# A decoder layer on one core: what is done on either side of its two stage seams

## The chip, the core and the metric

The kernel runs on one core of a Trainium2 chip. Five engines work in parallel, each in its own instruction stream: TensorE (PE, matmuls and transposes), VectorE (DVE), ScalarE (ACT), GpSimd (POOL) and SyncE (SP), whose queue issues all the DMA transfers here. The streams are written by hand, and one engine waits for another at a semaphore. The metric is the device time of one execution in microseconds (us); less is better.

## What is computed

x is 16 batches of 224 tokens with 512 features in float32, the context 16 batches of 750 tokens.

```python
x = x + _L0_attn_ref(_layernorm(x), w_qkv, w_out)        # 16 heads of 32, rotary, causal
x = x + _L0_xattn_ref(_layernorm(x), ctx_1024, Wq, Wk, Wv) # one head of 512, softmax over 750
x = x + _L0_ffn_ref(_layernorm(x), w_gate, w_up, w_down)   # inner size 2048
# in the ffn: weights rounded to -1, 0, 1 times mean|w|; activations rounded to int8 per token
```

## The kernel before

Three functions run one after the other: `self_attention` (stage 1), `cross_attention` (stage 2) and `feed_forward` (stage 3). Each opens its own SBUF buffers, PSUM banks, semaphores and an `nc.Block()` with a program for each engine; at the end of a block all engines meet at a barrier, and only then does any of them begin the next block. Before the barrier SP waits until its last stores have landed. Intermediate results x1 and x2 go through DRAM, since batches of 224 tokens become tiles of 128 rows in stage 3.

Stages 1 and 2 loop over the 16 batches, B = 16. Each engine's `body(b)` does the work for batch b that is due "here" (`here`), the projections of the next one (`ahead`), and the rest of the last one (`before`), so that PE always has matmuls between two steps of a softmax. `body` is called for b = -1 to 16; the middle calls are a hardware loop.

In stage 1 `body(b)` has four slots, s = 0 to 3, one for each group of four heads. A slot on PE is: `half_scores` (into the PSUM tensor `scores`), a quarter of the next batch's projections, `turn_probs` of the group before (12 transposes, in four lots), `attend` of that group. Between scores and transposes the group passes DVE (`maxima`), ACT (`exponentials`, four heads), DVE (`reciprocal_sums`) and POOL (`normalise`). The out projection of the batch before, `project_out`, runs in slot 1. In the last batch, b = 15, there is no next batch to project. There `fold_query_key(m)` makes the four chunks of the matrix Wq^T Wk for stage 2, two in slot 2 and two in slot 3: 4 matmuls each into `work` banks, then `folded_high` (ACT) and `folded_low` (DVE). The weights Wq and Wk go to the buffers `w_raw`, in which the feed-forward weights pass piece by piece through all batches to sum their magnitudes (`magnitudes` on ACT, three activations for a piece; piece b in body b, and in body 14, slot 3, also piece 15). `stack` re-arranges queries and keys by 16 small DMAs for each pair of groups. `body(16)` is the tail: the last group's transposes and `attend`, then the out projection of batch 15.

In stage 2 PE does for batch b `scores(b)` (48 matmuls), `turn_y(b + 1)`, `project_out(b - 1)`, `turn_probs(b)`, `project_query(b + 1)` (48 matmuls), `attend(b)` (72). The context arrives twice, as rows and transposed (`ctx_raw`, `ctx_t_raw`); ACT and DVE split each in a high and a low part. DVE also turns one piece of feed-forward weights per batch into signs (`ternary`), and SP stores them to `w_ternary` in DRAM.

Stage 3 loops over 28 tiles. Its gate and up weights, 4 MB, and down weights, 2 MB, are read from `w_ternary` once at its start. Before the first matmul of a tile stand on DVE: statistics, normalisation, the largest value, scales; on ACT rounding; on DVE the cast to int8; on PE two transposes; on ACT a copy.

## Time and profile before

| | us |
|---|---|
| median of 3 runs | 1439.17 (1438.36 to 1445.07) |
| the profiled execution, its own time | 1437.95 |
| its span, first to last instruction | 1436.2 |
| PE busy | 1367.4 (95%) |
| DVE, ACT, POOL busy | 1019.1, 816.8, 500.5 |
| stage 1 ends, first PE work of stage 2 | 607.4, 612.16 |
| stage 2 ends, first gate matmul of stage 3 | 1100.1, 1112.59 |

The profile is one execution. A timeline row gives an instruction's start and length and, in brackets, how long its engine stood idle before it and for whom. PE's granted clock has two levels, 2.4 GHz (1.00 in the rows) and 1.2 GHz (0.50).

### The profile page before, as it was taken

The numbers are of one execution on the slowest core, as the hardware profiler recorded it, in microseconds if no ns is written. First come the engines' busy times: TensorE is split into PE (matmuls) and PEld (weight loads), VectorE is DVE, ScalarE is ACT, GpSimd is POOL, SyncE is SP. The second block draws the span as 40 slices with busy tenths as digits, with TensorE's granted clock in tenths as the row PEclk, the third lists the DMA queues.
The fourth block names the chain that finished last, engine by engine and source line by source line (L and its number), as shares of the span: only waits on it lengthen the run. The fifth ranks groups of instructions, "written<-read, shape, count | busy, mean of one in ns | idle before, by whom it ended". The sixth has DMA issues, their size and how long they took to land. (4 is left out here: it accounts for less than half of the span.)

```text
span 1436.2 us, 30068 instructions
## 1 busy us (share of the span) xinstructions
PE 1367.4 (95%) x9746; PEld 1085.5 (76%) x9786; DVE 1019.1 (71%) x2975; ACT 816.8 (57%) x2099; POOL 500.5 (35%) x802
## 2 busy tenths in 40 slices
PE   6899999999999998869999999999995999999998
PEld 5788888888888886569999999999994444444443
DVE  4666667776676665458677776777664898988986
ACT  3577776777666776344344334443441677666775
POOL 4777777777777776201000100001000111111110
PEclk9899999999999999979999999999998999999999
DMA  6657676666676668177865665556533522121221
GB/s 205 166 143 177 166 182 176 163 170 171 169 172 166 175 166 217 45 211 198 226 197 180 201 210 185 178 190 217 185 102 110 170 74 80 66 66 66 74 79 45
DMA packets 110379, 220.44 MB, mean 153 GB/s; under 512 B 12832, under 2 KB 44048, under 8 KB 110320
## 3 DMA queue, kind: packets, MB, share of 16 engines
q1 hardware_dynamic: 110320, 219.70, 53.9%
q8 instruction: 32, 0.52, 0.2%
q14 instruction: 27, 0.22, 0.1%
HBM read 132.61 MB, written 28.31 MB: 112 GB/s over the span
## 5 line engine op out<-in xcount | busy, mean ns | idle before, releaser
L372 ACT ACTIVATE sa_probs<-sa_scores,sa_neg_max 112x224 f32<-112x224 f32 x256 | 116.4, 455 | 63.9 <-DVE sa_neg_max L503 63.9
L503 DVE CUSTOM_DVE_ANT_0 sa_scores<-sa_scores,sa_mask 112x224 f32<-112x224 f32 (+1 forms) x512 | 151.8, 368 | 0.3
L288 POOL TENSOR_TENSOR sa_probs<-sa_probs,sa_rsums 112x896 f32<-112x896 f32 x64 | 107.6, 1681 | 98.5 <-DVE sa_rsums L509 98.5
L43 POOL TENSOR_TENSOR rs_tmp<-mean_var,newton 112x2 f32<-112x2 f32 x32 | 6.3, 196 | 388.5 <-DVE mean_var L1220 383.0
L513 DVE COPY sa_probs_t<-sa_turned 112x336 f32<-112x336 f32 x128 | 64.4, 503 | 89.0 <-PE sa_turned L690 89.0
L1625 ACT ACTIVATE ff_gate<-ff_gate_psum,ff_scale_gate 128x512 f32<-128x512 f32 x112 | 74.2, 686 | 90.3 <-PE ff_gate_psum L1826 87.0
L1826 PE MATMUL ff_gate_psum<-ff_gate_w,ff_y_t 128*128 128x512 bf16 x421 | 110.6, 382 | 6.4 <-DMA ff_up_w<-w_ternary 4.9
L1832 PE MATMUL ff_up_psum<-ff_up_w,ff_y_t 128*128 128x512 bf16 x448 | 115.9, 381 | 0.0
L43 POOL TENSOR_TENSOR tile_tmp<-tile_mean_var,tile_newton 128x1 f32<-128x1 f32 x28 | 5.4, 192 | 312.8 <-DVE tile_mean_var L1671 254.2
L1346 PE MATMUL ca_bank<-ca_pt_hi,ca_ctx_hi 125*128 125x224 f32 x384 | 106.2, 276 | 1.5 <-DVE ca_pt_lo L1265 1.5
L690 PE MATMUL sa_turned<-identity,sa_probs 112*112 112x112 f32 x768 | 97.0, 262 | 9.5 <-ACT sa_probs_t L383 6.2
L1346 PE MATMUL ca_bank<-ca_pt_lo,ca_ctx_hi 125*128 125x224 f32 x384 | 105.2, 274 | 0.0
L1346 PE MATMUL ca_bank<-ca_pt_hi,ca_ctx_lo 125*128 125x224 f32 x384 | 104.9, 273 | 0.0
L1853 PE MATMUL ff_down_psum<-ff_down_w,ff_h_t 128*128 128x512 bf16 x435 | 100.4, 379 | 1.0 <-ACT ff_h_t L1635 0.3
L690 PEld LDWEIGHTS sa_turned<-identity,sa_probs 112*112 112x112 f32 x768 | 80.9, 135 | 22.0 <-ACT sa_probs_t L383 7.5
L375 ACT ACTIVATE sa_probs<-sa_scores,sa_neg_max 112x112 f32<-112x112 f32 x256 | 92.7, 362 | 0.0
L278 POOL TENSOR_TENSOR sa_swapped<-sa_swapped,sa_sin 128x448 f32<-128x448 f32 x64 | 73.5, 1149 | 51.7 <-DVE sa_swapped L493 51.7
L1709 DVE SCALAR_TENSOR_TENSOR ff_h<-ff_up_psum,ff_scale_up,ff_gate 128x512 f32<-128x512 f32 x112 | 83.4, 745 | 7.1 <-ACT ff_gate L1625 4.3
L1346 PE MATMUL ca_bank<-ca_ctx_t_hi,ca_qt_hi 128*112 128x376 f32 (+1 forms) x256 | 86.1, 336 | 1.9 <-DVE ca_qt_lo L1240 1.9
L1346 PE MATMUL ca_bank<-ca_ctx_t_lo,ca_qt_hi 128*112 128x376 f32 (+1 forms) x256 | 86.3, 337 | 0.0
L1346 PE MATMUL ca_bank<-ca_ctx_t_hi,ca_qt_lo 128*112 128x376 f32 (+1 forms) x256 | 86.2, 337 | 0.0
L1832 PEld LDWEIGHTS ff_up_psum<-ff_up_w,ff_y_t 128*128 128x128 bf16 x448 | 44.0, 98 | 53.6 <-issue 1.3
(181 smaller groups left out, 4247.7 us busy)
## 6 DMA issues: line engine op xcount, KB each, us to landing
sa_stacked<-sa_parts SPq DMA_DIRECT2D x512, 112.0 KB, 2.2
ca_ctx_t_raw<-in_context_t SPq DMA_DIRECT2D x32, 750.0 KB, 7.8
ca_ctx_raw<-in_context SPq DMA_DIRECT2D x32, 750.0 KB
sa_w_raw<-in_w_pieces SPq DMA_DIRECT2D x16, 768.0 KB, 5.1
ca_w_piece<-in_w_pieces SPq DMA_DIRECT2D x16, 768.0 KB, 5.1
x_in<-in_x SPq DMA_DIRECT2D x16, 448.0 KB, 4.1
sa_x_res<-in_x SPq DMA_DIRECT2D x16, 448.0 KB, 4.6
x<-sa_x_out SPq DMA_DIRECT2D x16, 448.0 KB, 5.7
```

The source lines that it names most:

```text
L278: nc.gpsimd.tensor_tensor(swapped[c % 2][:], swapped[c % 2][:], sin[:], ALU.mult).then_inc(rope_product, 1)
L288: nc.gpsimd.tensor_tensor(probs[gp][:, :, 0:2 * T], probs[gp][:, :, 0:2 * T], late, ALU.mult)
L372: nc.scalar.activation(probs[gp][:, h, 0:2 * T], scores[0:T, h, 0:2 * T], ACT.Exp, scale=-1.0, bias=neg_max[gp][:, G + h:G + h + 1], accum ...
L375: last = nc.scalar.activation(probs[gp][:, h, 2 * T:3 * T], scores[0:T, h, 2 * T:3 * T], ACT.Exp, scale=-1.0, bias=neg_max[gp][:, h:h + 1] ...
L503: last = nc.vector.tensor_tensor_reduce(block, block, rows, -1.0, -MASKED, ALU.add, ALU.min, neg_max[gp][:, n:n + 1])
L690: last = nc.tensor.transpose(turned[h % 2][0:T, n * T:(n + 1) * T], probs[gp][:, h, at:at + T], identity[0:T, 0:T])
L1346: last = mm(out, left(i, c), right(j, c), start=(c == 0 and k == 0), stop=(c == chunks - 1 and k == 2))
L1625: nc.scalar.activation(gate[c % 2][:], gate_psum[c % 2][:], ACT.Silu, scale=scale_gate[p][:]).then_inc(gate_ready, 1)
L1709: nc.vector.scalar_tensor_tensor(h[p][:, c * 512:(c + 1) * 512], up_psum[c % 2][:], scale_up[p][:], gate[c % 2][:], ALU.mult, ALU.mult).th ...
L1826: last = mm(gate_psum[c % 2][:], y_t[p][:, k, :], gate_w[:, k, c * 512:(c + 1) * 512], start=(k == 0), stop=(k == KC - 1))
L1832: last = mm(up_psum[c % 2][:], y_t[p][:, k, :], up_w[:, k, c * 512:(c + 1) * 512], start=(k == 0), stop=(k == KC - 1))
L1853: last = mm(down_psum[:], h_t[:, k, :], down_w[:, k, :], start=(k == 0), stop=(k == FC - 1))
```

## The change

Both seams are rebuilt.

**Stage 1, body 14.** The load of the next magnitudes piece now stands before `stack(b + 1, 0)` in the SP queue, in every batch from the second on. ACT does the three magnitudes of piece 14 in slot 0 and those of piece 15 in slot 2. Wq and Wk are loaded after the first stack, with the store of x1 between them.

**Stage 1, batch 15.** Fold 0 and fold 1 stand in slot 0, fold 2 in slot 2, fold 3 in slot 3, in parts between the transposes. The transposes of the first y of stage 2 (`turn_y(16)`) and the copies behind them run at the head of slot 0. The tail does two quarters of the out projection between the last transposes, and the last `attend` writes to `scores`. SP loads both contexts of batch 0 to buffers that outlive the stage (`Handover`). SP does not wait for the stores of x1 at the end.

**Stage 2.** It begins with `project_query(0)`. `project_out` waits for the second half of its input only at its third chunk. In body 15 DVE does `ternary` and the statistics of the first tile ahead of the residual, later the scales; in body 16 ACT rounds, DVE casts and PE transposes the first tile (`FirstTile`). The gate and up weights are loaded from `w_ternary` in bodies 14 to 16. SP does not wait for its stores at the end.

**Stage 3.** It begins with the first gate matmul on PE, and on ACT with one activation that loads the Silu table. The last wait of SP for the stores of stage 2 stands at its start.

```diff
+                if static and b == B - 1:
+
+                    sp.wait_ge(v_psum, 2 * B)
+                    handover.load_context_t(sp, context_t, 0)
+                    handover.load_context(sp, context, 0)
...
+                if ahead and before:
+                    stack(b + 1, 0)
+                if static and b == B - 2:
+
+                    sp.wait_ge(w_abs_ready, B - 1)
+                    sp.dma_start(w_raw[0][:], w_q.rearrange("(c p) n -> p c n", p=128)).then_inc(next_w_loaded, 16)
                 if before:
...
-                        sp.dma_start(w_raw[n][:], w.rearrange("(c p) n -> p c n", p=128)).then_inc(next_w_loaded, 16)
+                    sp.wait_ge(w_abs_ready, B)
+                    sp.dma_start(w_raw[1][:], w_k.rearrange("(c p) n -> p c n", p=128)).then_inc(next_w_loaded, 16)
...
             sp.wait_ge(x_loaded[1], 16 * (B // 2 + 1))
-            sp.wait_ge(x1_stored[0], 16 * (B // 2))
-            sp.wait_ge(x1_stored[1], 16 * (B // 2))
```

```diff
-                    if here and not last and s < 3:
+                    if here and not last and s < 3 and not (static and b == B - 2):
                         magnitudes(b, p, s)
+                    if static and b == B - 2:
+                        for piece, m in (((B - 2, 0), (B - 2, 1), (B - 2, 2)), (), ((B - 1, 0), (B - 1, 1), (B - 1, 2)), ())[s]:
+                            magnitudes(piece, piece % 2, m)
...
+            def fold_query_key(m, chunks):
                 pe.wait_ge(next_w_loaded, 32)
-                for c in range(KC):
+                for c in chunks:
                     last = mm(fold_banks[m][:], w_raw[0][:, c, m * 128:(m + 1) * 128], w_raw[1][:, c, :],
                               start=(c == 0), stop=(c == KC - 1))
-                last.then_inc(fold_psum, 1)
+                if chunks[-1] == KC - 1:
+                    last.then_inc(fold_psum, 1)
...
                     project_qk(b + 1, 0, 1)
+                if last:
+                    pe.wait_ge(v_ready, 2 * B)
+                    fold_query_key(0, range(KC))
+                    pe.wait_ge(yt_lo_ready, 2 * B + 2)
                 if before:
                     turn_probs(4 * b - 1, 1, 0)
                     turn_probs(4 * b - 1, 1, 1)
@@ -731,16 +749,27 @@
                     if not (static and b <= 0):
                         pe.wait_ge(at_lo_ready, 4 * b - 1)
                     project_qk(b + 1, 1, 0)
+                if last:
+                    pe.wait_ge(at_lo_ready, 4 * b - 1)
+                    fold_query_key(1, range(0, 2))
+                if static and b == B:
+                    pe.wait_ge(at_lo_ready, 4 * b - 1)
+                    project_out(b - 1, 0, 0)
                 if before:
...
+                    fold_query_key(2, range(2, 3))
                 if here:
                     turn_probs(4 * b + 1, 1, 2)
...
-                    fold_query_key(1)
+                    fold_query_key(2, range(3, KC))
```

```diff
                 here, ahead, ahead2, before, before2 = (not static or 0 <= b + n < B for n in (0, 1, 2, -1, -2))
                 if not here:
                     if static and b == B:
+                        sp.wait_ge(signs_stored[1], 16 * (B // 2))
+                        first.load_inner_weights(sp, w_ternary, 3)
                         sp.wait_ge(x2_ready, 2 * B)
                         sp.dma_start(token_rows(x2, B - 1), x2_out[1 - p][:]).then_inc(x2_stored[1 - p], 16)
-                        sp.wait_ge(signs_ready, B)
...
+
+                    sp.wait_ge(signs_ready, B)
+                    store_signs(B - 1, p)
+                    sp.wait_ge(ctx_t_ready, 2 * B)
+                    sp.wait_ge(signs_stored[1], 16 * (B // 2 - 1))
+                    first.load_inner_weights(sp, w_ternary, 1)
+                    sp.wait_ge(ctx_ready, 2 * B)
+                    sp.wait_ge(signs_stored[0], 16 * (B // 2))
+                    first.load_inner_weights(sp, w_ternary, 2)
...
                         sp.dma_start(tile_x[n][:], x2[n * 128:(n + 1) * 128, :]).then_inc(tile_loaded, 16)
+                    sp.wait_ge(signs_stored[0], 16 * (B // 2 - 1))
+                    first.load_inner_weights(sp, w_ternary, 0)
             whole_run(sp, body)
             sp.wait_ge(tile_loaded, 32)
-            sp.wait_ge(x2_stored[0], 16 * (B // 2))
-            sp.wait_ge(x2_stored[1], 16 * (B // 2))
-            sp.wait_ge(signs_stored[0], 16 * (B // 2))
-            sp.wait_ge(signs_stored[1], 16 * (B // 2))
...
+                if static and b == B - 1:
+                    ternary(b, p)
+                    first_tile_statistics()
...
                 passes = [(0, 0), (1, 0), (0, 1)]
                 for c in range(chunks):
+                    if second_half is not None and c == chunks // 2:
+                        pe.wait_ge(*second_half)
...
+                    turn_first_tile()
                 if before:
...
-            for c in range(NC):
-                for m, w in enumerate((gate_w, up_w)):
-                    sp.dma_start(w[:, :, c * 512:(c + 1) * 512], pieces[:, :, c, m, :]).then_inc(inner_w_loaded[c], 16)
+            for n in range(2):
+                sp.wait_ge(first.signs_stored[n], 16 * (B // 2))
+                sp.wait_ge(first.x2_stored[n], 16 * (B // 2))
...
+            nc.scalar.activation(warm[:], round_bias[:], ACT.Silu)
```

SP, from the end of stacking batch 15's first pair, before:

```order
L204 DMA sa_stacked0<-sa_parts0 32x2x448 x2
L234 DMA sa_w_raw1<-in_w_pieces 128x1536
L239 DMA x1<-sa_x1_out1 112x2x512
L244 DMA sa_w_raw0<-in_w_q 128x4x512
L244 DMA sa_w_raw1<-in_w_k 128x4x512
L204 DMA sa_stacked1<-sa_parts1 32x2x448
```

and now (`x1` is the store of batch 13, and the piece stands ahead of the 16 stacking DMAs):

```order
L208 DMA sa_stacked0<-sa_parts0 32x896
L208 DMA sa_stacked0<-sa_parts0 32x2x448 x3
L208 DMA sa_stacked0<-sa_parts0 32x896
L208 DMA sa_stacked0<-sa_parts0 32x2x448 x2
L250 DMA sa_w_raw0<-in_w_q 128x4x512
L254 DMA x1<-x_out1 112x2x512
L258 DMA sa_w_raw1<-in_w_k 128x4x512
L208 DMA sa_stacked1<-sa_parts1 32x2x448
```

The piece has left the place behind the stack. Wq is now the first of three transfers there and Wk the third.

PE, slot 0 of batch 15 after its scores, before (`sa_probs1` is the group before, `sa_work` a PSUM bank):

```order
L676 MATMUL sa_scores<-sa_stacked0 112x224
L677 MATMUL sa_scores<-sa_stacked0 112x112
L690 MATMUL sa_turned0<-identity,sa_probs1 112x112 x3
L690 MATMUL sa_turned1<-identity,sa_probs1 112x112 x3
L690 MATMUL sa_turned0<-identity,sa_probs1 112x112 x3
L690 MATMUL sa_turned1<-identity,sa_probs1 112x112 x3
L699 MATMUL sa_work0<-sa_probs_t1,sa_v0 32x224 x4
L702 MATMUL sa_work0<-sa_probs_t1,sa_v0 32x112 x4
L676 MATMUL sa_scores<-sa_stacked0 112x224
```

and now, where `sa_w_raw1,sa_w_raw0` are the matmuls of the fold:

```order
L689 MATMUL sa_scores<-sa_stacked0 112x224
L690 MATMUL sa_scores<-sa_stacked0 112x112
L657 MATMUL sa_work0<-sa_w_raw1,sa_w_raw0 128x512 x4
L703 MATMUL sa_turned0<-identity,sa_probs1 112x112 x3
L703 MATMUL sa_turned1<-identity,sa_probs1 112x112 x3
L657 MATMUL sa_work1<-sa_w_raw1,sa_w_raw0 128x512 x2
L703 MATMUL sa_turned0<-identity,sa_probs1 112x112 x3
L703 MATMUL sa_turned1<-identity,sa_probs1 112x112 x3
L657 MATMUL sa_work1<-sa_w_raw1,sa_w_raw0 128x512 x2
L713 MATMUL sa_work0<-sa_probs_t1,sa_v0 32x224 x4
L716 MATMUL sa_work0<-sa_probs_t1,sa_v0 32x112 x4
```

Eight matmuls of the fold now stand in slot 0, and the first four of them ahead of all transposes.

DVE, batch 15 of stage 2 after its last maximum, now (before, `ca_w_signs1` and `tile_bn` came behind all the `ca_pt_lo`):

```order
L1269 TENSOR_SCALAR ft_rows<-ca_w_piece1,ca_w_limit_minus 128x512 x3
L1273 SCALAR_TENSOR_TENSOR ft_w_signs1<-ca_w_piece1,ca_w_limit_plus,ft_rows 128x512 x3
L1223 BN_STATS tile_bn<-tile_x0 128x6
L1225 BN_AGGR tile_mean_var0<-tile_bn 128x2
L1348 SCALAR_TENSOR_TENSOR x_out0<-ca_bank4,ca_rsum,ca_x_res0 112x512
L1348 SCALAR_TENSOR_TENSOR x_out0<-ca_bank5,ca_rsum,ca_x_res0 112x512
L1333 TENSOR_TENSOR ca_pt_lo<-ca_bank6,ca_pt_hi 125x448
L1333 TENSOR_TENSOR ca_pt_lo<-ca_bank7,ca_pt_hi 125x448
L1333 TENSOR_TENSOR ca_pt_lo<-ca_bank0,ca_pt_hi 125x448
L1325 TENSOR_TENSOR ca_total<-ca_sums1 112x2
L1328 RECIPROCAL ca_rsum<-ca_total 112x2
L1229 TENSOR_SCALAR tile_y<-tile_x0,tile_mean_var0,tile_rstd0 128x512
```

The weights' signs and the first tile's statistics now stand ahead of the residual (`x_out0`) and the split of the probabilities.

## Rows read from the trace of the kernel before

**Rows 1.** The page: busy tenths of PE in 40 slices of the span.
```profile
PE   6899999999999998869999999999995999999998
```

**Rows 2.** Timeline of PE, last batch of stage 1: start, length, line, operation, idle before.
```profile
557.47 0.36 PE L676 MATMUL sa_scores<-sa_stacked 128*112 128x224 f32 x1
...
564.70 1.37 PE L690 MATMUL sa_turned<-identity,sa_probs 112*112 112x112 f32 x6 [5.12 <-ACT sa_probs_t L383]
...
568.04 0.53 PE L676 MATMUL sa_scores<-sa_stacked 128*112 128x224 f32 x1
...
578.51 3.65 PE L645 MATMUL sa_work<-sa_w_raw 128*128 128x512 f32 x8
```

**Rows 3.** Timeline of PE, from the last slot into the second batch of stage 2.
```profile
598.21 0.79 PE L690 MATMUL sa_turned<-identity,sa_probs 112*112 112x112 f32 x6
...
612.16 1.73 PE L1374 MATMUL ca_bank<-identity,y 112*128 112x112 f32 x8 [4.73 <-PEq L71]
...
615.17 0.55 PE L1346 MATMUL ca_bank<-ca_yt_hi,folded_hi 128*128 128x224 f32 x1 [1.03 <-DVE ca_yt_lo L1232]
...
624.22 0.43 PE L1346 MATMUL ca_bank<-ca_ctx_t_hi,ca_qt_hi 128*112 128x376 f32 x1 [1.90 <-DVE ca_qt_lo L1240]
...
641.23 2.83 PE L1386 MATMUL ca_bank<-identity,ca_probs 112*125 112x112 f32 x12 [6.18 <-ACT ca_probs L1117]
...
650.12 0.27 PE L1346 MATMUL ca_bank<-ca_pt_hi,ca_ctx_hi 125*128 125x224 f32 x1
```

**Rows 4.** Timeline of ACT, around the same two places.
```profile
560.85 0.63 ACT L397 ACTIVATE sa_w_raw<-sa_w_raw 128x512 f32<-128x512 f32 x1 [2.90 <-DMA sa_w_raw<-in_w_pieces]
...
635.47 1.47 ACT L1141 CAST ca_ctx_hi<-ca_ctx_raw 125x1536 fp32r<-125x1536 f32 x1 [9.22 <-DMA ca_ctx_raw<-in_context]
...
637.96 0.96 ACT L1110 CAST ca_yt_hi<-ca_bank 128x448 fp32r<-128x448 f32 x2
```

**Rows 5.** DMA issues, 530 to 612 us: KB each, median us from issue to landing.
```profile
sa_stacked<-sa_parts SPq DMA_DIRECT2D x43, 112.0 KB, 2.6
...
sa_w_raw<-in_w_q SPq DMA_DIRECT2D x1, 1024.0 KB, 8.2
...
sa_w_raw<-in_w_k SPq DMA_DIRECT2D x1, 1024.0 KB, 6.5
```

**Rows 6.** Timeline of the SP queue, around the last batch of stage 1.
```profile
544.29 11.19 SPq L204 DMA_DIRECT2D sa_stacked<-sa_parts  x16
...
556.64 0.46 SPq L244 DMA_DIRECT2D sa_w_raw<-in_w_q  x1
```

**Rows 7.** Timeline of POOL, the last normalisation of stage 1.
```profile
597.19 0.93 POOL L289 TENSOR_TENSOR sa_probs<-sa_probs,sa_rsums 112x448 f32<-112x448 f32 x1
```

**Rows 8.** Busy us of PE, PEld, DVE, ACT, POOL, then PEclk, of one window.
```profile
626.00:628.00 2.00, 2.00 (x8) 1.94 (x8) 2.00 (x3) 0.25 (x1) 0.00 (x0) 0.50 1.03 219
```

**Rows 9.** Timeline of DVE, end of stage 2 and start of stage 3.
```profile
1086.05 2.08 DVE L1206 SCALAR_TENSOR_TENSOR ca_w_signs<-ca_w_piece,ca_w_limit_plus,ca_w_minus 128x512 bf16<-128x512 f32 x3
...
1100.14 0.75 DVE L1278 SCALAR_TENSOR_TENSOR ca_x_out<-ca_bank,ca_rsum,ca_x_res 112x512 f32<-112x512 f32 x1 [1.92 <-PE ca_bank L1346]
...
1105.66 0.06 DVE L1663 MEMSET ff_round_bias<- 128x1 f32 x1 [4.77 <-PEq L880]
...
1108.03 0.69 DVE L1668 BATCH_NORM_STATS2 tile_bn<-tile_x 128x6 f32<-128x512 f32 x1
...
1112.86 0.15 DVE L1694 TENSOR_TENSOR ff_scale_up<-ff_y_unit,w_mean 128x1 f32<-128x1 f32 x1
...
1116.17 0.75 DVE L1709 SCALAR_TENSOR_TENSOR ff_h<-ff_up_psum,ff_scale_up,ff_gate 128x512 f32<-128x512 f32 x1 [3.16 <-ACT ff_gate L1625]
...
1125.89 0.15 DVE L1729 RECIPROCAL ff_scale_h<-ff_h_unit 128x1 f32<-128x1 f32 x1
```

**Rows 10.** Timeline of PE, `project_out(15)` in stage 2 and the first gate matmuls of stage 3.
```profile
1094.31 0.48 PE L1346 MATMUL ca_bank<-ca_value_w_hi,ca_ut_hi 128*112 128x512 f32 x1 [1.28 <-DVE ca_ut_lo L1240]
...
1112.59 1.49 PE L1826 MATMUL ff_gate_psum<-ff_gate_w,ff_y_t 128*128 128x512 bf16 x3 [3.96 <-DMA ff_up_w<-w_ternary]
```

393 lines of the change are left out of this document (240 added, 153 removed).

## The prediction

> **What bounds the kernel.** The page's slices come first: PE is 90% busy or more in nearly all of them, with dips in slices 14 to 16 and in slice 31, the two seams [rows 1]. Between the seams time is matmul time, and nothing that this change does there can be seen. So the change is worth what it takes from the seams. I then went along PE's timeline through each seam, and at each idle stretch looked up on the engine that it names what that engine was waiting for. The sum is made against the profiled execution: 1437.95 us with a span of 1436.2. The median of the runs is 1439.17, 1.2 more.
>
> **Seam 1, slot 0 of batch 15.** PE starts it at 557.47 and ends at 568.04, 10.6 us [rows 2]. In it stand 5.12 us of idle time for ACT [rows 2], and ACT itself waited for the magnitudes piece, issued behind the stack, until 560.85 [rows 4]. The change takes this wait away. But fold 0 is now at the head of the slot, in front of the transposes, and it needs Wq and Wk. Before, the fold began at 578.51 [rows 2], so their landing had no price. When do they land? The first stack is issued until 544.29 + 11.19 = 555.48 [rows 6], and Wq, 448 KB of x1 and Wk follow, 2496 KB. Before, the piece, x1 and Wq (768 + 448 + 1024 = 2240 KB) stood in that place; Wq was issued at 556.64 [rows 6] and landed 8.2 us later [rows 5], at 564.8, so 9.3 us after 555.5. In proportion Wk now lands 10.4 us after 555.5, at 565.9; with only the 256 KB more at the rate of the last part, at 565.3. I take 565.3 (bounds: 556.6 + 6.5 [rows 5] = 563.1, and 569 as before). PE will have done the transposes of y and the scores by about 559.8 and stand idle for 5.5 us: the old stall comes back under another name. Behind it are fold 0 (3.65 [rows 2]), two lots of transposes of 0.5, fold 1 (3.6) and `attend` (0.7), 8.9 us, and after such a wait PE runs at 1.2 GHz for a time: the transposes of 564.70 took 1.37 us against 0.79 of those at 598.21 [rows 2, 3]. I add 2.2. Slot 0 ends at 576.4, 8.4 later than before.
>
> The Trainium skill (DMA: Bandwidth & Descriptors, "Queues, rings and completion order") says that each DMA engine takes the descriptors of a ring in order. By that Wk can't pass x1 and Wq.
>
> **Slots 1 to 3.** Slot 1 took until about 577.6, 0.9 before the fold at 578.51 (its scores and transposes, [rows 2]), so 9.6; it is PE work as before, without the slow first microseconds (-1.1): 8.5. Slots 2 and 3 took (598.21 - 577.6) / 2 = 10.3 each. From each goes one fold of 3.65 [rows 2]; that leaves 6.6 each, 13.2 in all. The softmax chain could hold them, but a group's transposes come a slot after its scores. The last slot ends at 568.04 + 8.4 + 8.5 + 13.2 = 598.1, against 598.21 [rows 3]: so far the fold has gained nothing but the wait that it now has itself.
>
> **Tail.** The last group's probabilities were ready at 597.19 + 0.93 [rows 7], just when PE came. The chain from scores to there was 10.2 us with the fold in front of its transposes; now 8.4, but PE is there after 6.6: 1.8 us of idle time, to 599.8. The tail's work is the same; two quarters of the out projection fill the 0.9 us that PE stood between transposes, but the last two now wait 1.0 for the split of the last `attend`. The tail ends at 608.2, against 607.43 (612.16 less the wait of 4.73 [rows 3]).
>
> **Barrier.** PE's 4.73 us [rows 3] were the residual (0.7), the store's landing (about 3) and the barrier (0.8). No row of before shows the barrier without a landing in front of it; between 0.3 (little more than an instruction like the `MEMSET` of 0.06 that follows one [rows 9]) and 1.5 (what 4.73 leaves after the residual and a landing of 2.6, as that of the small transfers [rows 5]) I take 0.8. The landing is not waited for now; its issue is (0.4). Stage 2 starts at 608.2 + 0.7 + 0.4 + 0.8 = 610.1; I take 610.2, not 612.16: -1.9.
>
> **Start of stage 2.** Before, from 612.16 to `attend(0)` at 650.12 it took 38.0 us [rows 3]. The transposes, the copies and their wait go, 615.17 - 612.16 less 0.4 for the sum of weights: -2.6. Then `project_query(0)` as before, the same 1.9 of wait. The 6.18 us before 641.23 [rows 3] go back to the second half of the context rows, which landed at 635.47 after ACT had waited 9.22 [rows 4]. With contexts loaded from about 575 on they are there long before 610. What comes next is the softmax itself: the copies of y (0.96 [rows 4]) and the exponentials (1.2), with their handovers 2.3 us of idle time: -3.9. Transposes of the probabilities after a short wait: -0.5. That is 31.0. The clock is the open term. A wait of 1.90 at 624.22 [rows 3] was followed by 1.2 GHz from 626 to 628 [rows 8], so short gaps of about 2 us can bring it down. If it never falls, this part is 26 us; if it falls as often as before, 31. I take 29.5, `attend(0)` at 639.7, and seam 1 gives 650.12 - 639.7 = **10.4 us**, between 8 and 14.
>
> The Trainium skill (TensorE: Matmul & The Clock Gate, "HAM oscillation") puts the fall down to long idle gaps between bursts. By that rule the 2 us gaps would cost nothing, and the part would be 26 and the time 3.5 less; the row at 626 speaks against it.
>
> **Seam 2, end of stage 2.** DVE now does the signs of batch 15, which began with the 2.08 at 1086.05 [rows 9] (3.3 in all, by my estimate), and the statistics, three pieces like the 0.69 [rows 9], in front of the residual; its free time there is some 3 us, so the split of the probabilities comes 0.35 late. PE's 1.28 of wait in `project_out(15)` [rows 10] are covered by the first half's matmuls, against 0.3 for the new transposes. Net -0.65: the last residual starts at 1099.5, not 1100.14 [rows 9]. It ended at 1100.14 + 0.75 = 1100.89, and the barrier let DVE go at 1105.66 after 4.77 of idle time [rows 9], of which the landing of the last stores is about 3.7. Without the wait for it the barrier opens about 1.1 after the residual's end, at 1101.35. That is -4.3. The gate and up weights, 4 MB, are issued from about 1055 to 1087; Wq's 1024 KB took 8.2 us [rows 5], so they have landed by about 1095.
>
> **Start of stage 3.** PE stood until 1112.59, for weights [rows 10]. Now the first matmul can go at once. What is late next is DVE: the first tile's product `ff_h` started at 1116.17, 10.5 after the start [rows 9]. In program order in front of it stands the whole chain of tile 1, from 1108.03 to 1112.86 + 0.15, 5.0 us [rows 9], which begins at the start now. So `ff_h` starts 5.0 after it: -5.5. To the scale of h, 1125.89 [rows 9], it took 9.7; with weights there, 0.6 less. Seam 2 gives 4.3 + 5.5 + 0.6 = **10.4 us**, between 9 and 11.5. The down weights are loaded behind 0.5 MB instead of 5 MB, and are no bound.
>
> **Sum.** 1437.95 - 20.8 = 1417.1, and 1.2 more for the median: about 1418.
>
> **Rivals.**
> A, Wq and Wk are there in time, since fewer other transfers are under way: the idle 5.5 and the slow clock behind it (2.2) go, of which the tail gives 1 back. 1411. Against it: 9.3 us for 2240 KB.
> B, the barrier costs the same without SP's own waits, as something else in it waits for the stores: +2.6 at the first, by the landing's length, and +3.7 at the second, so 1424. For it: the profile doesn't show which part of the 4.73 and 4.77 is whose.
> C, the clock stays up in the short gaps of both seams: 1414.5.
> D, slower: the piece in front of the stack. It is in every batch. The stack for batch 15 is issued until 555.48 and its last part lands 2.6 us [rows 5] after its issue at 554.8, when PE wants it at 557.47 [rows 2]: no slack to speak of. If the 768 KB held the stack up by more than the idle time of SP before it (5 us in each batch), PE would wait in 13 batches. From 1.6 us each, 20.8 over the 13 batches, the gain is gone; at 2.5 each, 32.5, the time is 1418 + 32.5 = 1450, slower. Against it: the piece takes about 5 us and is issued right behind the residual's load, while SP waits for POOL anyway.
> E, the last batch goes by the softmax chain and not by PE, and Wk lands at 569 as before: +8, 1426; with B 1433, no change.
>
> **How the numbers follow.** Forecast 0.63, A 0.08, B 0.07, C 0.09, D 0.05, E 0.04, E with B and the like 0.04. The forecast's own range is 1413 to 1423. With A, C and the edge of B the range is 1410 to 1425, which leaves out under 0.2. Faster by over 0.5% (7.2 us, about what a measurement can tell) is all but D and the last: 0.90. Same 0.05, slower 0.05.
>
> **What would show it.** Right: PE idle about 5 us before the first fold, for a DMA of `in_w_k`; slots 2 and 3 near 6.7 us; stage 2 starting within 2 us of 610; the transposes of probabilities near 630; stage 3 starting at 1101 less the gain of seam 1, and its first `ff_h` 5.0 us behind. Wrong: a first fold at 560 (A); a gap of over 4 us at a barrier (B); waits of `sa_scores` for `sa_stacked` in the middle batches (D).

## The result

| | before | changed |
|---|---|---|
| median of the runs | 1438.76 us (1437.51 to 1445.07) | 1415.35 us (1414.91 to 1417.12) |
| the profiled execution, its span | 1437.95, 1436.2 | 1414.91, 1413.1 |
| ratio, 95% interval | | 0.9831 (0.9814 to 0.9847) |

The forecast was 1418 (1410 to 1425), 20.8 us less; it is 23.4 less by the medians and 23.1 by the spans, 1.7% and clear of the noise. The page of the changed kernel, its busy times and the slices of PE:

```profile
PE 1365.4 (97%) x9786; PEld 1081.7 (77%) x9786; DVE 1018.6 (72%) x2975; ACT 815.8 (58%) x2100; POOL 499.3 (35%) x802
...
PE   6899999999999998989999999999999999999998
```

Counted from 1, the dips of before are slices 16 to 18 (8, 8, 6) and slice 31 (5) [rows 1]; the prediction calls the first three 14 to 16. Now slices 16 and 18 show 8, and slice 31 is full.

**Seam 1.** The timeline of PE in the changed kernel, from the scores of batch 15 to the first `attend` of stage 2 (the columns are those of rows 2):

```profile
558.44 0.34 PE L689 MATMUL sa_scores<-sa_stacked 128*112 128x224 f32 x1
...
565.96 6.27 PE L657 MATMUL sa_work<-sa_w_raw 128*128 128x512 f32 x8 [6.52 <-DMA sa_w_raw<-in_w_k]
...
577.49 0.36 PE L689 MATMUL sa_scores<-sa_stacked 128*112 128x224 f32 x1
...
585.91 0.36 PE L689 MATMUL sa_scores<-sa_stacked 128*112 128x224 f32 x1
...
592.39 0.36 PE L689 MATMUL sa_scores<-sa_stacked 128*112 128x224 f32 x1
...
600.82 0.79 PE L703 MATMUL sa_turned<-identity,sa_probs 112*112 112x112 f32 x6 [1.78 <-POOL sa_probs L301]
...
613.17 0.39 PE L1502 MATMUL ca_bank<-w_total,ft_ones 128*128 128x3 f32 x2 [1.97 <-DVE ft_ones L1207]
...
620.29 0.43 PE L1415 MATMUL ca_bank<-ca_ctx_t_hi,ca_qt_hi 128*112 128x376 f32 x1 [1.28 <-DVE ca_qt_lo L1308]
...
631.42 1.72 PE L1455 MATMUL ca_bank<-identity,ca_probs 112*125 112x112 f32 x12 [1.88 <-ACT ca_probs L1149]
...
639.79 0.28 PE L1415 MATMUL ca_bank<-ca_pt_hi,ca_ctx_hi 125*128 125x224 f32 x1
```

To be seen: 6.52 us of idle time ahead of the first fold, for Wk; slots 1 to 3 of 8.42, 6.48 and 6.65 us; 1.78 of wait in the tail for the last normalisation; a gap of 1.97 at the barrier where there were 4.73 [rows 3]; and no wait for a context in stage 2. The time when Wk lands, in the DMA issues:

```profile
sa_w_raw<-in_w_q SPq DMA_DIRECT2D x1, 1024.0 KB, 6.2
...
sa_w_raw<-in_w_k SPq DMA_DIRECT2D x1, 1024.0 KB, 9.3
```

They were issued at 555.26 and 556.49, so Wq landed at 561.5 and Wk at 565.8, in the order of their issue.

The clock, in windows (busy us of PE, PEld, DVE, ACT, POOL, then PEclk):

```profile
566.00:571.00 5.00, 5.00 (x6) 2.11 (x7) 0.00 (x0) 0.00 (x0) 0.00 (x0) 0.50 0.99 218
...
602.00:605.00 3.00, 3.00 (x12) 2.43 (x11) 0.18 (x2) 0.44 (x1) 0.00 (x0) 0.50 0.00 0
...
613.00:628.00 15.00, 13.55 (x95) 13.35 (x96) 12.11 (x21) 7.69 (x10) 1.88 (x8) 1.00 0.90 295
...
633.00:636.00 3.00, 3.00 (x16) 3.00 (x16) 2.97 (x4) 2.26 (x4) 0.00 (x0) 0.50 0.74 207
...
1091.00:1093.00 2.00, 2.00 (x6) 0.72 (x5) 0.00 (x0) 0.94 (x3) 1.51 (x7) 0.50 0.58 181
```

PE runs at 1.2 GHz (0.50) behind the wait for Wk, behind the tail's 1.78 and behind the 1.88 of 631.42, but at 2.4 GHz (1.00) for the whole of 613 to 628, behind a gap of 1.97.

**Seam 2.** The timeline of DVE there:

```profile
1088.12 0.75 DVE L1348 SCALAR_TENSOR_TENSOR x_out<-ca_bank,ca_rsum,ca_x_res 112x512 f32<-112x512 f32 x1 [1.94 <-PE ca_bank L1415]
...
1089.82 0.69 DVE L1735 BATCH_NORM_STATS2 tile_bn<-tile_x 128x6 f32<-128x512 f32 x1 [0.95 <-PEq L914]
...
1094.71 0.74 DVE L1776 SCALAR_TENSOR_TENSOR ff_h<-ff_up_psum,ft_scale_up,ff_gate 128x512 f32<-128x512 f32 x1
...
1102.75 0.15 DVE L1796 RECIPROCAL ff_scale_h<-ff_h_unit 128x1 f32<-128x1 f32 x1
```

The barrier costs DVE 0.95 us instead of 4.77, and the first product comes 4.89 us after the start of the stage instead of 10.51 [rows 9]. PE starts with the stage:

```profile
1089.96 1.84 PE L1889 MATMUL ff_gate_psum<-ft_inner_w,ft_y_t 128*128 128x512 bf16 x4 [1.88 <-PEq L914]
```

Step by step (us; a length before from the rows of before, the sum of the differences is the change of the span):

| stretch | before | changed | difference | forecast |
|---|---|---|---|---|
| up to the first scores of batch 15 | 557.47 | 558.44 | +0.97 | in the next row |
| slot 0 | 10.57 | 19.05 | +8.48 | +8.4 |
| slots 1 to 3 | 30.17 | 21.55 | -8.62 | -8.5 |
| wait ahead of the tail | 0 | 1.78 | +1.78 | +1.8 |
| tail, to its last matmul | 9.22 | 10.38 | +1.16 | -0.8 |
| gap at the barrier | 4.73 | 1.97 | -2.76 | -2.7 |
| stage 2 up to `attend(0)` | 37.96 | 26.62 | -11.34 | -8.5 |
| **seam 1** | | | **-10.33** | **-10.4** |
| `attend(0)` to the last residual's end | 450.77 | 449.08 | -1.69 | -0.65 |
| idle DVE at the barrier | 4.77 | 0.95 | -3.82 | -3.7 |
| to the first `ff_h` | 10.51 | 4.89 | -5.62 | -5.5 |
| to the scale of h | 9.72 | 8.04 | -1.68 | -0.6 |
| to the end | 310.31 | 310.35 | 0 | 0 |
| **seam 2** | | | **-12.8** | **-10.4** |

### The profile page after: what moved, and what is told of

Its sections match the earlier page's. It is cut to its first block and busy times, and to the rows that moved or that the text cites. A ratio compares the mean times of both kernels' runs of the same rounds, so it can differ in the third digit from the quotient of the medians.

```text
span 1413.1 us, 30085 instructions
## 1 busy us (share of the span) xinstructions
PE 1365.4 (97%) x9786; PEld 1081.7 (77%) x9786; DVE 1018.6 (72%) x2975; ACT 815.8 (58%) x2100; POOL 499.3 (35%) x802
## 5 line engine op out<-in xcount | busy, mean ns | idle before, releaser
L1916 PEld LDWEIGHTS ff_down_psum<-ff_down_w,ff_h_t 128*128 128x128 bf16 x448 | 43.8, 98 | 53.1 <-issue 0.5
L1122 ACT CAST ca_ut_hi<-ca_bank 128x448 fp32r<-128x448 f32 x32 | 17.1, 535 | 110.8 <-PE ca_bank L1415 110.8
L395 ACT COPY sa_probs_t<-sa_turned 112x336 f32<-112x336 f32 x128 | 57.7, 450 | 37.8 <-PE sa_turned L703 35.7
L292 POOL TENSOR_TENSOR sa_rope_sum<-sa_swapped,sa_rope_sum 128x448 f32<-128x448 f32 x64 | 75.5, 1180 | 5.0
L1782 DVE TENSOR_REDUCE ff_h_max<-ff_h 128x1 f32<-128x512 f32 x112 | 76.2, 680 | 1.1
```

Source lines behind the costliest of these rows:

```text
L292: nc.gpsimd.tensor_tensor(rope_sum[c % 2][:], swapped[c % 2][:], rope_sum[c % 2][:], ALU.add).then_inc(qk_ready, 1)
L395: nc.scalar.copy(probs_t[gp][:, h, :], turned[0][0:T, 0:3 * T]).then_inc(turned_act, 1)
L1782: nc.vector.tensor_reduce(h_max[:, c:c + 1], h[p][:, c * 512:(c + 1) * 512], AX_X, ALU.max, apply_absolute_value=True).then_inc(max_ready, 1)
L1916: last = mm(down_psum[:], h_t[:, k, :], down_w[:, k, :], start=(k == 0), stop=(k == FC - 1))
```

## The experiments

All are edits of the changed kernel unless said otherwise. A single profile can't be compared by its span: in the changed kernel run twice the scores of batch 15 start at 558.44 and at 556.08. The 2.4 us arise before 49 us, where the stretches at 1.2 GHz lie in other places (at 33 to 39 us the clock is 0.81 and 0.68, at 39 to 45 us 0.76 and 1.00). Windows of 39 to 45 us of the changed kernel, and of the changed kernel run again:

```profile
39.00:45.00 6.00, 4.11 (x24) 3.99 (x24) 3.51 (x20) 3.73 (x13) 3.03 (x3) 0.76 0.74 214
```

```profile
39.00:45.00 6.00, 5.22 (x47) 4.92 (x45) 4.50 (x23) 4.60 (x19) 2.09 (x2) 1.00 0.76 211
```

So the profiles are compared stretch by stretch, and the times by medians.

**1. The fold late again.**

```diff
                 if last:
                     pe.wait_ge(v_ready, 2 * B)
-                    fold_query_key(0, range(KC))
                     pe.wait_ge(yt_lo_ready, 2 * B + 2)
...
                 if last:
-                    pe.wait_ge(at_lo_ready, 4 * b + 1)
-                    fold_query_key(2, range(0, 2))
+                    pe.wait_ge(x1_ready, 2 * b)
+                    fold_query_key(0, range(KC))
```

(slot 2 now has folds 0 and 1, slot 3 has 2 and 3, each whole, with the copies of ACT and DVE moved likewise.)

> The changed kernel with the four folds back in the slots of the kernel before: two in slot 2, two in slot 3 of batch 15. Theory (PE's work only moves between slots; what the early fold costs is its own wait for Wk, the slow clock behind it and the short tail wait): slot 0 falls from 19.05 us to 5.7, slot 1 gets a wait of about 1.7 for the softmax, slots 2 and 3 go from 6.5 to 10.3 each, the tail loses its wait of 1.78 and its slow stretch. Stage 1 ends 9 to 11 us sooner than in the changed kernel, time about 1406, between 1404 and 1409. Rival (spreading the fold is worth what slots 2 and 3 saved, and the waits only move elsewhere): the 7.6 us come back in slots 2 and 3, and slots 0 and 1 wait for the softmax instead of for Wk, time 1414 to 1418.

1414.37 us (1414.16 to 1414.50), ratio 0.9833 (0.9812 to 0.9854): no difference from the changed kernel, and in the range of the rival. PE's timeline:

```profile
558.29 0.34 PE L689 MATMUL sa_scores<-sa_stacked 128*112 128x224 f32 x1
...
560.11 0.76 PE L703 MATMUL sa_turned<-identity,sa_probs 112*112 112x112 f32 x6 [0.82 <-DVE yt_lo L493]
...
562.68 0.79 PE L703 MATMUL sa_turned<-identity,sa_probs 112*112 112x112 f32 x6 [1.80 <-ACT sa_probs_t L395]
...
564.55 0.97 PE L713 MATMUL sa_work<-sa_probs_t,sa_v 112*32 112x224 f32 x8 [1.08 <-ACT sa_probs_t L395]
...
565.82 0.53 PE L689 MATMUL sa_scores<-sa_stacked 128*112 128x224 f32 x1
...
576.65 0.36 PE L689 MATMUL sa_scores<-sa_stacked 128*112 128x224 f32 x1
...
608.52 0.50 PE L1490 MATMUL ca_bank<-w_total,ft_ones 128*128 128x3 f32 x2 [1.97 <-DVE ft_ones L1195]
...
628.43 2.19 PE L1443 MATMUL ca_bank<-identity,ca_probs 112*125 112x112 f32 x12 [1.88 <-ACT ca_probs L1137]
```

The theory's mechanism is there, its size is not. Slots 2 and 3 take 10.28 and 10.27 us, so 7.4 come back there, and slot 1 takes 10.83 instead of 8.42, as the rival had it; slot 0 falls to 7.53. From the first scores to `attend(0)` it is 78.51 us instead of 81.35, 2.84 less. Slot 0 still has 3.7 us of waits, for the split of y and for the copies of ACT, and behind them the clock is down as before (566 to 571 at 0.50). The expectation's own lengths (5.7, 10.1, 20.6 and 9.2) made 45.6 from the first scores to the end of stage 1, 7.2 less than the changed kernel's 52.76; its "9 to 11" was more than they give. It is 48.27, 4.5 less. Then the start of stage 2 falls to 1.2 GHz, which it doesn't do in the changed kernel (28.28 instead of 26.62 from its first matmul to `attend(0)`), and stage 3 has a slow stretch behind its first tile:

```profile
566.00:571.00 5.00, 5.00 (x17) 4.01 (x18) 2.82 (x19) 1.94 (x9) 1.05 (x2) 0.50 0.94 208
...
609.00:611.00 2.00, 2.00 (x11) 2.00 (x11) 1.87 (x5) 1.99 (x2) 0.00 (x0) 0.50 0.88 267
...
1104.00:1106.00 2.00, 2.00 (x9) 0.90 (x8) 2.00 (x4) 2.00 (x4) 0.00 (x0) 0.50 0.00 0
```

From the first `ff_h` to the first down matmul it is 15.57 instead of 14.05. So a gain of 4.5 became 2.8, and about 1 of it is in the median. That the late folds bring the stretch in stage 3 about is not shown: two profiles with the folds where the changed kernel has them have one too, that of experiment 7 (0.50 at 1108 to 1111) with 15.70 us there and that of experiment 5 with 15.67.

**2. The fillers.** If the clock gives back what the waits release, PE must be kept busy in them. A filler is a matmul of 128x512 of no use into a PSUM bank that is free there, about 0.24 us (24 took 5.70). First 24 of them in the wait for Wk alone:

```diff
                     pe.wait_ge(v_ready, 2 * B)
+                    for n in range(24):
+                        mm(work[0][:], w_hi[3][:, n % 4, 0:128], w_hi[3][:, n % 4, :], start=True, stop=True)
                     fold_query_key(0, range(KC))
```

> The changed kernel with 24 matmuls of no use (128x512 each, about 5.5 us in all, their result is overwritten) put into PE's 6.5 us of wait for Wk at the head of batch 15. Theory: half the price of the early fold is the slow clock behind the wait (1.2 GHz until 571.9, of which PE was busy 5.9 us): fold 0 takes 3.65 instead of 6.27, slot 0 becomes 3 us shorter, time about 1412.4, between 1411 and 1414. Rival: the clock falls all the same, or the softmax chain holds slot 0 at 19 us: 1415.

1413.26 us (1407.83 to 1417.20), ratio 0.9828 (0.9793 to 0.9862): too wide a spread to tell theory from rival. The profile tells more:

```profile
556.79 5.70 PE L744 MATMUL sa_work<-sa_w_hi 128*128 128x512 f32 x24
...
563.91 3.70 PE L657 MATMUL sa_work<-sa_w_raw 128*128 128x512 f32 x8 [1.42 <-DMA sa_w_raw<-in_w_k]
```

The fold takes 3.70 instead of 6.27 and slot 0 16.91 instead of 19.05: the slow clock behind the wait was 2.1 us. But up to `attend(0)` only 1.2 are left; the slow stretches now lie at 596 to 600 and 610 to 614.

Then in all the waits of the seams:

```diff
+                if static and b == B:
+                    pe.wait_ge(exp_ready, 8 * B)
+                    for n in range(7):
+                        mm(scores[:, 1, :], w_hi[3][:, n % 4, 0:128], w_hi[3][:, n % 4, :], start=True, stop=True)
...
             whole_run(pe, body)
+            for n in range(3):
+                mm(scores[:, 1, :], w_hi[3][:, n % 4, 0:128], w_hi[3][:, n % 4, :], start=True, stop=True)
...
+                if isinstance(b, int) and b == 0:
+                    fill(5)
                 pe.wait_ge(qt_ready, 2 * b + 2)
...
+                if isinstance(b, int) and b == 0:
+                    fill(7)
```

> The same, and such matmuls also in the tail's wait (7), at the end of stages 1 and 2 (3 each), in stage 2 ahead of scores(0) (5) and of the first transposes of probabilities (7). Theory (what the clock still costs in the changed kernel is the stretches at 1.2 GHz at 564 to 572, 602 to 606, 632 to 636 and 1090 to 1094): 3.0 + 1.6 + 1.9 us less, the last one nothing since DVE sets the start of stage 3; time about 1409, between 1407 and 1412. Rival (the clock doesn't follow PE's short waits, so filling them only costs the matmuls themselves): 1412 to 1416.

1412.53 us (1410.82 to 1413.69), ratio 0.9821 (0.9801 to 0.9841). The window of 558 to 636 us:

```profile
558.00:636.00 78.00, 72.98 (x474) 55.23 (x473) 44.91 (x139) 37.77 (x111) 17.91 (x30) 1.00 0.62 195
```

The clock is up through the whole seam, as the theory had it, and the stretch up to `attend(0)` is 77.15, 4.2 less than in the changed kernel. But the median moved by 2.8 only, by ratios that overlap, and 1412.53 lies above the theory's range and in the rival's. In the profile it is 307.39 us from the first down matmul to the end, against 304.34, with a slow stretch in the last tiles of stage 3 (0.60 at 1405 to 1408 us). None of the experiments edits that part, and it takes 303.2 to 307.4 us in their profiles.

And with the late folds, with 3, 7 and 3 fillers in the three waits of slot 0, none in the tail, where no wait is left, and the others as above:

```diff
                 if last:
                     pe.wait_ge(v_ready, 2 * B)
+                    for n in range(3):
+                        mm(work[0][:], w_hi[3][:, n % 4, 0:128], w_hi[3][:, n % 4, :], start=True, stop=True)
                     pe.wait_ge(yt_lo_ready, 2 * B + 2)
...
+                if last:
+                    for n in range(7):
+                        mm(work[0][:], w_hi[3][:, n % 4, 0:128], w_hi[3][:, n % 4, :], start=True, stop=True)
                 if before:
                     turn_probs(4 * b - 1, 1, 2)
```

> The kernel with the late folds (two in slot 2, two in slot 3), with such matmuls in the three waits of slot 0 (3, 7 and 3), at the end of stages 1 and 2 and in the first two waits of stage 2. Theory: the late folds saved 2.8 us up to attend(0) and lost them to stretches at 1.2 GHz behind it; with the clock kept up both are had: 1414.4 less 3.1 (565 to 572), 1.6 (608 to 612) and 1.8 (629 to 633), about 1408, between 1406 and 1411, the fastest of all. Rival (late folds are worth nothing apart from the clock): the same as the kernel with all the fillers, 1409 or above.

1406.81 us (1405.68 to 1406.84), ratio 0.9782 (0.9764 to 0.9801): faster than the changed kernel by 8.5 us by the medians and 7 by the ratios, within the theory's range.

```profile
557.00:606.00 49.00, 45.10 (x282) 28.91 (x282) 24.07 (x107) 23.18 (x88) 14.60 (x17) 1.00 0.57 176
...
606.00:632.00 26.00, 24.83 (x181) 23.45 (x180) 21.04 (x35) 14.90 (x24) 3.75 (x14) 1.00 0.82 251
```

```profile
605.25 0.38 PE L1508 MATMUL ca_bank<-w_total,ft_ones 128*128 128x3 f32 x2 [1.29 <-DVE ft_ones L1205]
...
623.53 1.53 PE L1461 MATMUL ca_bank<-identity,ca_probs 112*125 112x112 f32 x12 [0.27 <-ACT ca_probs L1147]
...
631.21 0.37 PE L1413 MATMUL ca_bank<-ca_pt_hi,ca_ctx_hi 125*128 125x224 f32 x1 [0.78 <-DVE ca_pt_lo L1331]
```

Now four kernels differ in two things, and the stretch from the first scores of batch 15 to `attend(0)` gives the price of each:

| | waits left empty | waits filled |
|---|---|---|
| folds early, as changed | 81.35 | 77.15 |
| folds late | 78.51 | 73.64 |

Filling is worth 4.2 and 4.9 us, the late folds 2.8 and 3.5. Each entry is one profile. The stretch is 81.35 to 81.77 in the profile of the changed kernel and in four more that have the same edits up to there, but experiment 4 shows an execution in which the same waits cost less. That the late folds alone gained so little in the median fits slow stretches elsewhere; it is argued, not shown.

**3. The same fillers in the kernel before.**

```diff
+                    for n in range(20):
+                        mm(work[0][:], w_hi[3][:, n % 4, 0:128], w_hi[3][:, n % 4, :], start=True, stop=True)
...
+            for n in range(15):
+                mm(scores[:, 1, :], w_hi[3][:, n % 4, 0:128], w_hi[3][:, n % 4, :], start=True, stop=True)
...
+                    fill(8)
...
+                    fill(25)
```

> The kernel before, with matmuls of no use in PE's waits at seam 1 alone: 20 in the wait of 5.12 us of batch 15, 15 at the end of stage 1, 8 ahead of scores(0), 25 ahead of the first transposes of probabilities. Theory (a good part of what seam 1 cost was the slow clock: PE was busy at 1.2 GHz for about 5.3 us at 565 to 570.5, 5.8 at 612 to 619, 3.3 at 625 to 628.7 and 4.5 at 641 to 645.6): half of these 18.9 comes back, less what then waits for a transfer: 5 to 9 us faster than before, about 1431. Rival (transfers set every step there, so a faster PE only waits longer): within 2 us of the kernel before.

1438.22 us (1436.04 to 1440.98), ratio 0.9991 (0.9978 to 1.0003): the rival, and the theory's 1431 is out. PE's timeline:

```profile
604.17 3.57 PE L851 MATMUL sa_scores<-sa_w_hi 128*128 128x512 f32 x15
...
609.06 0.96 PE L1386 MATMUL ca_bank<-identity,y 112*128 112x112 f32 x8 [1.32 <-PEq L71]
...
630.35 5.91 PE L1358 MATMUL ca_bank<-folded_hi 128*128 128x512 f32 x25
...
638.42 1.53 PE L1400 MATMUL ca_bank<-identity,ca_probs 112*125 112x112 f32 x12 [2.16 <-ACT ca_probs L1123]
```

The clock is at 1.00 from 557 to 646, and still it is 90.63 us from the first scores of batch 15 to `attend(0)`, against 92.65. The transposes of the probabilities start 29.4 us after the stage's first transposes (638.42 less 609.06), against 29.1 (641.23 less 612.16 [rows 3]), and 5.91 us of filler and 2.16 of wait stand ahead of them: the context rows set that step, and a faster PE only waits longer. In the kernel before the slow clock was covered by transfers but for 2.0 us of this stretch, which the medians don't show; it became a price of its own once the change had taken these away.

**4. The barriers.**

```diff
             sp.wait_ge(x_loaded[1], 16 * (B // 2 + 1))
+            sp.wait_ge(x1_stored[0], 16 * (B // 2))
+            sp.wait_ge(x1_stored[1], 16 * (B // 2))
...
             sp.wait_ge(tile_loaded, 32)
+            for n in range(2):
+                sp.wait_ge(signs_stored[n], 16 * (B // 2))
+                sp.wait_ge(x2_stored[n], 16 * (B // 2))
```

> The changed kernel with SP waiting again for its last stores ahead of both barriers. Theory: PE's gap at the first barrier goes from 1.97 to about 4.7 us and the clock is down at the start of stage 2, as before (the query's 48 matmuls took 7.1 instead of 5.6), DVE's gap at the second from 0.95 to about 4.7: +2.8, +1.5 and +3.8, about 1423.5. Rival B of the prediction (something else in the barrier waits for the stores in any case): no change, 1415.

1423.13 us (1417.04 to 1424.15), ratio 0.9897 (0.9876 to 0.9919). On PE and on DVE:

```profile
610.88 0.59 PE L1507 MATMUL ca_bank<-w_total,ft_ones 128*128 128x3 f32 x2 [4.76 <-DVE ft_ones L1212]
```

```profile
1092.96 0.69 DVE L1740 BATCH_NORM_STATS2 tile_bn<-tile_x 128x6 f32<-128x512 f32 x1 [3.77 <-PEq L916]
```

The landings cost 2.79 us (4.76 less 1.97) and 2.82 (3.77 less 0.95), and behind the longer gap the start of stage 2 is at 1.2 GHz again, 29.17 us to `attend(0)` instead of 26.62. Together 8.2; the medians differ by 7.8. Rival B is out, and the second landing was put too dear by 1: of the 3.82 us that went there 2.8 is the landing, and what the other 1.0 was stays open.

The profiled execution is the fastest of the five, 1417.04, only 2 us above that of the changed kernel. In it the clock took less elsewhere:

```profile
597.35 0.79 PE L705 MATMUL sa_turned<-identity,sa_probs 112*112 112x112 f32 x6 [1.78 <-POOL sa_probs L303]
...
603.10 0.71 PE L621 MATMUL sa_work<-sa_w_hi,sa_at_hi 128*112 128x512 f32 x2 [0.89 <-DVE sa_at_lo L531]
```

These are the same two waits of the tail as in the changed kernel, but here PE stays at 2.4 GHz behind the 1.78 (1.00 at 599 to 606), and the tail takes 8.78 us instead of 10.38. Slot 0 takes 17.38 instead of 19.05. So one and the same wait brings the clock down in one execution and not in another.

**5. The contexts.**

```diff
-                    sp.wait_ge(v_psum, 2 * B)
-                    handover.load_context_t(sp, context_t, 0)
-                    handover.load_context(sp, context, 0)
...
                 if not here:
+                    if static and b == -1:
+                        handover.load_context_t(sp, context_t, 0)
+                        handover.load_context(sp, context, 0)
```

> The changed kernel with both contexts of batch 0 loaded at the start of stage 2, as before. Theory: the second half of the context rows lands 23 us after the start of stage 2, its copy on ACT stands ahead of the exponentials, and the transposes of the probabilities start about 29 us after the start as before (641.23 - 612.16) instead of 18.3: attend(0) starts about 9 us later, time about 1424, between 1421 and 1427. Rival (the loads are hidden behind query and scores anyway, and stage 2 owes its faster start to the clock): within 2 us of 1415.

1430.11 us (1428.53 to 1435.17), ratio 0.9943 (0.9927 to 0.9960): 15 us, more than expected.

```profile
628.37 0.65 PE L1416 MATMUL ca_bank<-ca_ctx_t_hi,ca_qt_hi 128*112 128x376 f32 x1 [7.04 <-DVE ca_qt_lo L1309]
...
645.76 2.83 PE L1456 MATMUL ca_bank<-identity,ca_probs 112*125 112x112 f32 x12 [6.16 <-ACT ca_probs L1150]
```

From the first matmul of the stage to `attend(0)` it is 40.58 us, 14 more than the changed kernel and 4 more than the kernel before (650.12 less 613.68, where the same matmul stands there). A further 2.9 are lost from there to the last residual (451.98 instead of 449.08), of which the expectation had nothing and whose cause is open. Two waits come back, not one: ACT copies the first context in front of the query, so `scores(0)` wait 7.04 us, and then the exponentials wait for the context rows. This is the largest single part of the change. The prices of experiments 4 to 6 (7.8, 14.8 and 7.3) add up to 29.9, more than the 23.4 of the whole; 3.8 of it is what the change costs from slot 0 to the tail by the table, and the prices need not be independent of each other.

**6. The gate and up weights.**

```diff
-                    sp.wait_ge(signs_stored[0], 16 * (B // 2 - 1))
-                    first.load_inner_weights(sp, w_ternary, 0)
...
                 sp.wait_ge(first.x2_stored[n], 16 * (B // 2))
+            for c in range(NC):
+                first.load_inner_weights(sp, w_ternary, c)
```

(The three other early loads and the waits ahead of them go likewise.)

> The changed kernel with the gate and up weights loaded at the start of stage 3, as before, and the first tile still prepared in stage 2. Theory: the first gate matmul waits about 6.9 us from the start of the stage, as the 1112.59 - 1105.66 of before; the first product of DVE comes at about 9 instead of 4.9 and the scale of h 1.7 later still: +5.5 to +7, time about 1421.5. Rival (the first tile prepared ahead brought the gain alone, and the weights come early enough chunk by chunk): +1 at most, 1415 to 1416.5.

1422.61 us (1421.29 to 1424.48), ratio 0.9891 (0.9868 to 0.9915), 7.3 more than the changed kernel and a little more than expected.

```profile
1095.94 1.49 PE L1881 MATMUL ff_gate_psum<-ft_inner_w,ft_y_t 128*128 128x512 bf16 x3 [10.17 <-DMA ft_inner_w<-w_ternary]
```

The first gate matmul comes 8.45 us after the stage's start (1095.94 less 1087.49), the first product at 11.73 instead of 4.89, and the scale 1.2 later still. With the first tile ready and the weights not, the first product comes no sooner than before (10.51): the first tile prepared ahead gave nothing in this run. But the loads stand here behind SP's wait for the last stores, which in the kernel before was paid ahead of the barrier; the first gate matmul comes 8.45 us after the stage's start, and there 6.93 (1112.59 less 1105.66). Without these 1.5 us the product would come at about 10.2 by estimate, 0.3 sooner than before. What the weights would give without the first tile was not tried.

**7. The Silu table.**

```diff
-            nc.scalar.activation(warm[:], round_bias[:], ACT.Silu)
```

> The changed kernel without the activation that loads the Silu table ahead of stage 3's first gate. Theory (DVE's chain of tile 1 sets the first product at 4.9 us after the start of the stage, and the first gate activation is done long before): no change, 1415. Rival (the table load then stands in front of the first gate activation and this in front of the product): up to 1.3 us more, 1416.5.

1416.16 us (1413.73 to 1418.85), ratio 0.9838 (0.9817 to 0.9859). The first product comes at 4.91 us instead of 4.89 and the scale of h 8.05 behind it instead of 8.04, so this line costs and gains nothing there; the medians can't be told apart.

**8. The piece in front of the stack.**

```diff
-                if ahead and not before:
+                back = not static or b < B - 2
+                if ahead and (back or not before):
                     stack(b + 1, 0)
...
-                if ahead and before:
+                if ahead and before and not back:
                     stack(b + 1, 0)
```

> The changed kernel with the magnitudes piece behind the first stack again in batches 1 to 13, in front of it only for batch 15. Theory (the order in the SP queue is free in these batches, since the traces show the first slot of batch 15 at 557.47 before and 558.44 after, of which the moved transposes are 0.76): 1415, within 1. Rival D of the prediction in either sense (the piece ahead of the stack holds scores up a little in each batch): 0.2 us in each of 13 batches would give 1412.5.

1413.52 us (1412.16 to 1418.59), ratio 0.9844 (0.9817 to 0.9870): 1.5 below the theory's 1415, but no difference that can be told from none. Its scores of batch 15 start at 555.97, which is within what one kernel shows (556.08 and 558.44). The middle batches settle it: from the first scores of batch 4 to those of batch 14 it is 343.08 us, in the changed kernel 343.23 and 343.15 when run again, and in the kernel before 343.57. Rival D is out, in either sense.

**9. The changed kernel again, and a little more.**

> The changed kernel again, on the same chip and in the same rounds as the three others: 1415.35 within 1.5 us, so that 1406.81 of the kernel with the late folds is about 8 us below it and not a matter of the chip.

1414.97 us (1413.42 to 1416.90), ratio 0.9840 (0.9820 to 0.9859).

The little more is an edit of the kernel with late folds and filled waits; slot 1 leaves that quarter of `project_out` out, and slot 2 keeps the other half of fold 0:

```diff
-                    for n in range(7):
-                        mm(work[0][:], w_hi[3][:, n % 4, 0:128], w_hi[3][:, n % 4, :], start=True, stop=True)
+                    pe.wait_ge(at_lo_ready, 4 * b - 1)
+                    project_out(b - 1, 0, 0)
...
-                    if here:
+                    if here and not last:
                         project_out(b - 1, 0, 0)
...
+                if last:
+                    pe.wait_ge(x1_ready, 2 * b)
+                    fold_query_key(0, range(0, 2))
```

> The fastest one so far (late folds, waits filled; 1406.81) with a quarter of project_out(14) in place of the seven fillers in slot 0, and half of fold 0 at the end of slot 1. Theory: real work of 1.4 us takes the place of filler, and half a fold covers the 0.37 us that PE waited for the second stack in slot 2: 1.4 to 1.8 us less, 1405 to 1405.5. Rival (the stack of the second pair, which SP issues until about 572, sets slot 2, or the split of the last attend comes too late): no change, 1406.5 to 1407.5.

1406.19 us (1404.39 to 1409.71), ratio 0.9776 (0.9750 to 0.9801), between theory and rival. In the profile the stretch up to `attend(0)` is 72.09, 1.55 less than 73.64, as the theory had it; the medians differ by 0.6, which can't be told from nothing. One of its slow stretches lies in stage 3 at 1396 to 1399 (0.56), where the kernel that it is compared with has none.

## Why the forecast held, and which of its steps did not

The time and the range held, and so did most terms. That seam 1 came out right to 0.1 us (`attend(0)` at 639.79, forecast 639.7) is luck in part: slot 0 ended 1.1 later than forecast and the tail took 2.0 more, and the start of stage 2 took 2.9 less. Seam 2 gave 2.4 more than forecast, and that is the miss of the whole.

- **Slot 0 and Wk.** The mechanism was right, the slot ends 1.1 late. Forecast: PE idle 5.5 us, Wk at 565.3, end of the slot at 576.4. Measured: 6.52, 565.96, 577.49. The landing makes 0.7 of it, the matmuls behind it 0.4 (11.53 instead of 11.1). The fold at 1.2 GHz was priced well: 2.2, and 2.1 by experiment 2. "The old stall comes back under another name" is shown by experiment 1 in part: moving the folds away takes out the wait for Wk, but slot 0 has waits of its own of 3.7 us, which the fold covered. The forecast spoke of these nowhere.
- **The transposes of y** (`turn_y(16)`). They stand ahead of the scores, 0.76 us by the timeline (557.68 to 558.44), and make most of the +0.97 of the table's first row. The forecast has them in its "the transposes of y and the scores by about 559.8", and they have no price there: PE waits for Wk behind them in any case. So the first two rows are one term, 9.45 against 8.4.
- **Slots 1 to 3, the wait ahead of the tail.** Right to 0.2 us.
- **The tail.** "The tail ends at 608.2" failed: 611.20, of which 1.0 came with slot 0 and 2.0 is the tail itself, 10.38 where 8.4 was forecast. The greater part is the slow clock behind the wait of 1.78 (0.50 at 602 to 605), which was not thought of here though the same was weighed for stage 2: with the clock up the same tail takes 8.78 (experiment 4), so 1.6. The other 0.4 lies in the sum, which has a slip: the forecast's own terms, 9.22 as before less 0.9 that is filled plus 1.0 for the split, make 9.3 and not 8.4.
- **The barriers.** Right: 1.97 and 0.95 (forecast 2.0 and 1.1). Experiment 4 shows the landing at each; at the second it is 2.8 and not about 3.7.
- **Start of stage 2.** The waits were the right ones and each a little shorter: 1.28 ahead of the scores, where 1.9 was forecast, and 1.88 ahead of the transposes of probabilities, where 2.3 was. The clock was the open term, "if it never falls, this part is 26 us, if it falls as often as before, 31. I take 29.5"; it is 26.62. It falls once, at 632 to 636, which costs some 1.5 us by the distance of the matmuls there (0.21 against 0.11 us, 14 of them). So rival C held neither here nor in the tail: the clock fell in both, here less often than was taken. Its 1414.5 lies nearer to the measured time than the forecast, but not for its reason.
- **Seam 2.** The term mis-sized is "to the scale of h ... 0.6 less": 1.68. In the kernel before, DVE stood there for PE, and PE for the weights (0.98 us at 1121.13, for `ff_up_w`):

```profile
1123.14 0.75 DVE L1709 SCALAR_TENSOR_TENSOR ff_h<-ff_up_psum,ff_scale_up,ff_gate 128x512 f32<-128x512 f32 x1 [1.49 <-PE ff_up_psum L1832]
```

With the weights there these 1.49 go whole. The other is the end of stage 2, -1.69 instead of -0.65: 1.34 of it lie behind the start of `attend(15)`, where the wait of 1.28 in `project_out` is gone, and DVE's extra work ahead of the split cost nothing (the wait ahead of `attend(15)` is 1.47, as before). The other 0.35 lie in the batches ahead of it and have no known cause.
- Rival A is out by the 6.52 us, B by experiment 4, D by experiment 8, E by slot lengths of 6.5 and by Wk at 565.96.

On the clock the rows say two things. In the changed kernel waits of 1.78 and 1.88 us are followed by 1.2 GHz (0.50 in the windows of 602 and 633), and a gap of 1.97 is not (1.00 at 613 to 628). And in the profile of experiment 4 the same wait of 1.78 is not followed by it either (1.00 at 599 to 606). The Trainium skill (TensorE: Matmul & The Clock Gate, "HAM oscillation") puts the fall down to long idle gaps between bursts. By that rule neither the 1.78 nor the 1.88 would have cost clock; this trace has a fall behind each, and the measurement decides. Filled waits kept the clock up in each of the four kernels in which a whole seam was filled.
